# A decoder block in fp32: the context product from two packed transposes in two matmuls, with new instruction orders for the second half

## The chip, the cores and the metric

One core of a Trainium2 chip runs the whole program. The metric is device time in microseconds (us) of one execution, here the median of three runs. The core has a matrix engine (PE), whose weight loads have a row of their own in the profile (PEld), a vector engine (DVE), an activation engine (ACT), GpSimd (POOL) and SyncE (SP), which issues the transfers. Each engine runs its own instructions in order, and the engines wait for each other by semaphores.

## The reference

The input x is 2 x 2048 x 512, the context is 2 x 77 x 512, all fp32.

```python
x = x + _L0_attn_ref(_layernorm(x), Wq, Wk, Wv, Wo)      # linear attention: relu(rope(q)), relu(rope(k)), vk = v_pad^T k
x = x + _L0_xattn_ref(ctx_1024, _layernorm(x), W_a, W_p, V_p)
x = x + _L0_ffn_ref(_layernorm(x), rhs)                  # int8 quantised product, 512 x 512

def _L0_xattn_ref(q, c_t, W_a, W_p, V_p):                # q is the context, c_t the normalised x
    p_t = Sq * sigmoid(tanh(c_t @ W_p.T) @ V_p.T)        # a position in the context for each row
    window = clip(int(p_t) - 2 + arange(4), 0, Sq - 1)   # four context rows
    scores = qw . W_a . c_t
    gauss = exp(-square(window - p_t) / 2)
    a_t = softmax(scores) * gauss
    return a_t @ qw                                      # weights times context rows
```

The last line is what the change is about. The kernel doesn't gather the four rows. It holds the weights of a tile as a 128 x 81 matrix (77 context rows and the clipped ones beside them, zero outside the window) and multiplies that by the 81 context rows.

## The kernel before

The 4096 rows are 32 tiles of 128 rows (`NT = 32`), 16 for each batch element. The first half (steps `a_step`) computes q, k and the sums for the linear attention, up to about 290 us of the span. Then comes a passage (`seam`), and then the second half (`b_step(i)`, i from 2 on), which carries each tile through three residual sums. The order of the instructions on each engine is written by hand: `b_step` of each engine calls one function after another, each for a tile of its own lag. There is no loop on the chip and no scheduler, and the only links between engines are the semaphores that these functions wait for and raise. After the last tile has entered, the same `b_step` runs on with those calls left out whose tile doesn't exist.

An fp32 value is multiplied as a high part (the fp32r rounding of it) and a low part (the rest). `product` (L1216 on) issues three matmuls for each chunk of 128: high by high, high by low, low by high. The steps of a tile t that the text names:

- PE: `qn_transposes` (L1406, four transposes into bank 0), `attention_product` (L1224, bank 1, 12 matmuls), `x1_transposes` (L1427), `score_product` (L1438), `att_transpose` (L1447, one transpose of the 128 x 81 weights into bank 4), `context_product` (L1224 into bank 5, 3 matmuls over 81 partitions), `integer_transposes` (L1468), `last_product` (L1482), `keep_warm` (L1489, matmuls whose result nobody reads, in the last steps only).
- DVE: `first_sum` (L1021), `second_sum` (L1096), `attention` (L1083, weights from exponent, 1/sum and gauss), `attT_lo` and `qT_lo` (both through `split_lo`, L795), `denominators` (L1001), `row_maximum` (L1101), `context_lo` (L795, once per batch element, in the passage), `k_lo` (L885), `last_output` (L1120, L1123).
- ACT: `attT_out` and `qT_hi` (through `split_hi`, L472), `context_hi` (L472, in the passage), `last_norm` (L707), `quantise` (L715), `integers_out` (L722), `row_scale` (L729).
- POOL: `head_products` (L405), `normalise_q` (L414), `norm_scale` (L325, L327), `column_scales` (L424), `output` (L431).

Of the kernel before, what the change touches and what calls it, by code (L numbers as in the profile page):

```python
# [21 lines left out]
P = 128  # L22
# [15 lines left out]
def decoder_kernel(nc, x, x_T, ctx_nat, ctx_T, wq, wk, wv, wo, wa_T, wp_T, v_p, rhs_T, rope, positions,  # L38
# [3 lines left out]
    CW = ctx_nat.shape[1]  # L42
    CP = ctx_T.shape[3]
    SQ = ctx_nat.shape[1] - 2 * WINDOW
# [11 lines left out]
    with ExitStack() as ctx:  # L56
# [6 lines left out]
        def sem(name):  # L63
# [13 lines left out]
        cv = sb("cv", [CW, B, D], F32)  # L77
# [4 lines left out]
        pos_s = sb("pos_s", [P, 3, CW], F32)  # L82
        vp_s = sb("vp_s", [P, PH], F32)
# [42 lines left out]
        cvh, cvl = R[0:CW, 2], R[0:CW, 3]  # L126
        aTh, aTl = (R[0:CW, 4, n, 0:2 * P].rearrange("p (s n) -> p s n", s=2) for n in range(2))
# [3 lines left out]
        att = wsum[:, 0, 0:2 * CW].rearrange("p (s n) -> p s n", s=2)  # L131
        gau = wsum[:, 0, 2 * CW:4 * CW].rearrange("p (s n) -> p s n", s=2)
        junk = wsum[:, 0, 4 * CW:4 * CW + PH]
# [17 lines left out]
        expd = psAT[:, P:P + CW]  # L151


        w_in = {n: sem(f"in_{n}") for n in
                (*(f"{w}{c}" for w in ("wq", "wk") for c in range(DC)), "wv", "wo", "wa", "wp", "vp", "rhs", "rope", "pos", "mask", "id", "cT", "cn")}
# [50 lines left out]
        def run(a_step, seam, b_step, first, last):  # L206

            for i in range(FIRST, NT):
                a_step(i)
            seam()  # L210
            for i in range(first, NT + last):
                b_step(i)

# [9 lines left out]
        LATE = NT - 2  # L223
        FIRST = 4
# [8 lines left out]
        def _(sp):  # L233
# [34 lines left out]
            def a_step(i):  # L268
# [7 lines left out]
                if i == T - 2:  # L276
                    load(wv_s[:, :, :], chunked(wv), "wv")
                    load(mask_s[:, :], head_mask, "mask")
                    load(wo_s[:, :, :], chunked(wo), "wo")
                    load(cv[:, :, :], ctx_nat.rearrange("b n d -> n b d"), "cn")  # L280
                    load(pos_s[:, :, :], positions, "pos")
                    load(vp_s[:, :], v_p.broadcast_to([P, PH]), "vp")
# [8 lines left out]
            def store(t):  # L291
# [3 lines left out]
                else:  # L295
                    sp.wait_ge(s["outd_set"], t - LATE + 1)
                    sp.dma_start(out_t[t], xin[:, t % 2, :]).then_inc(stored[t % 2], 16)
# [7 lines left out]
            run(a_step, lambda: None, b_step, -2, 7)  # L305
# [5 lines left out]
        def _(pool):  # L311
# [121 lines left out]
            def b_step(i):  # L433
                if has(i, -3):
                    head_products(i + 3)
                if has(i, 3):
                    norm_scale(3, i - 3, 0, "y8_set", i - 3 - 3)
                if has(i, 0):
                    norm_scale(2, i, 0, "e_set", i - 3)
                if has(i, 6) and i - 6 < LATE:  # L440
                    column_scales(i - 6)
                if has(i, -3):
                    normalise_q(i + 3)
                if has(i, 6) and i - 6 < LATE:
                    output(i - 6)

            def seam():
                k_rope(NT - 1)
                q_rope(NT - 2)
# [3 lines left out]
                head_products(0)  # L453
                head_products(1)
                normalise_q(0)
                head_products(2)
                normalise_q(1)
                head_products(3)
                normalise_q(2)
                head_products(4)  # L460
                normalise_q(3)
                norm_scale(2, 0, 0, "e_set", 0)
                norm_scale(2, 1, 0, "e_set", 0)
                normalise_q(4)

            run(a_step, seam, b_step, 2, 6)


        @block.scalar
        def _(act):  # L470
# [154 lines left out]
            def context_hi(n):  # L625
# [3 lines left out]
                split_hi(cvh[:, n, :], cv[:, n, :], "cvh_set")  # L629
# [64 lines left out]
            def attT_out(t):  # L694
# [4 lines left out]
                split_hi(aTh[:, t % 2, :], psAT[0:CW, 0:P], "aTh_set")  # L699
# [31 lines left out]
            def b_step(i):  # L731
                if has(i, 2):
                    distances(i - 2)
                if has(i, 1):
                    score_scale(i - 1)
                if has(i, 2):
                    gauss(i - 2)
                if has(i, 2):
                    exponent(i - 2)
                if has(i, 5):  # L740
                    quantise(i - 5)
                if has(i, 1):
                    hidden(i - 1)
                if has(i, 4):
                    last_norm(i - 4)
                if has(i, -2):
                    qT_hi(i + 2)
                if has(i, 0):
                    x1T_out(i)
                if has(i, 1):  # L750
                    half_tanh(i - 1)
                if has(i, 2):
                    attT_out(i - 2)
                if has(i, 1):
                    position(i - 1)
                if has(i, 6) and i - 6 < LATE:
                    row_scale(i - 6)
                if has(i, 5):
                    integers_out(i - 5)

            def seam():
                k_hi(NT - 1)
                m_hi(0, 0, psX)
# [5 lines left out]
                m_hi(0, 3, psQ)  # L769
                context_hi(0)  # L770
                qT_hi(0)
                ksum_out(1, psQ)
                m_hi(1, 0, psY[0])
                qT_hi(1)
                m_hi(1, 1, psY[1])
                m_hi(1, 2, psY[2])
                context_hi(1)
# [3 lines left out]
                qT_hi(2)  # L781
                hidden(0)
                qT_hi(3)
                x1T_out(1)
                half_tanh(0)
                score_scale(0)
                position(0)

            run(a_step, seam, b_step, 2, 6)


        @block.vector
        def _(dve):
# [283 lines left out]
            def attention(t):  # L1077
# [5 lines left out]
                dve.scalar_tensor_tensor(att[:, t % 2, :], expd, sm_[:, t % 4, 6:7], gau[:, t % 2, :],  # L1083
                                         ALU.mult, ALU.mult).then_inc(s["a_set"], 1)

            def attT_lo(t):
# [4 lines left out]
                split_lo(aTl[:, t % 2, :], psAT[0:CW, 0:P], aTh[:, t % 2, :], "aTl_set")  # L1091
# [25 lines left out]
            def last_output(t):  # L1117

                dve.wait_ge(s["P8_done"], t + 1)
                dve.scalar_tensor_tensor(xin[:, t % 2, :], psF[:, :], sm_[:, t % 4, 10:11], rsb[:, :],  # L1120
                                         ALU.mult, ALU.mult).then_inc(s["yd_set"], 1)
                dve.wait_ge(s["yd_set"], t - LATE + 1)
                dve.tensor_tensor(xin[:, t % 2, :], q_x[:, t, :], xin[:, t % 2, :], ALU.add)\  # L1123
                    .then_inc(s["outd_set"], 1)

            def b_step(i):
                if has(i, 2):
                    above_window(i - 2)
                if has(i, -2):
                    inverse_denominators(i + 2)  # L1130
                if has(i, 2):
                    below_window(i - 2)
                if has(i, 5):
                    quant_scale(i - 5)
                if has(i, 2):
                    best_score(i - 2)
                if has(i, 5):
                    inverse_scale(i - 5)
                if has(i, 4):
                    norm_bias(3, i - 4, 0)  # L1140
                if has(i, 2):
# [7 lines left out]
                if has(i, 0):  # L1149
                    statistics(2, i, "x1_set")  # L1150
# [4 lines left out]
                if has(i, 1):  # L1155
                    hidden_sum(i - 1)
                if has(i, 3):
                    mean_variance(3, i - 3, "normed3")
                if has(i, 0):
                    mean_variance(2, i, "e_set")  # L1160
                if has(i, 4):
                    row_maximum(i - 4)
                if has(i, -3):
                    denominators(i + 3)
                if has(i, 2):
                    attT_lo(i - 2)
                if has(i, -2):
                    qT_lo(i + 2)

            def seam():  # L1170
                m_lo(0, 0, psX)
                k_lo(NT - 1)
                k_add(NT - 1)
                q_centre(NT - 1)
                q_mul(NT - 1)
                m_lo(0, 1, psT)
                last_y_out(2)
# [417 lines left out]
```

## Time and profile before

| | us |
|---|---|
| median of 3 runs | 537.98 |
| lowest and highest | 537.11, 538.75 |
| the profiled execution | 535.96 |
| its span | 533.8 |

| engine | busy us | share of the span |
|---|---|---|
| PE | 525.4 | 98% |
| DVE | 458.1 | 86% |
| PEld | 426.1 | 80% |
| POOL | 412.2 | 77% |
| ACT | 289.4 | 54% |

The granted TensorE clock is full (1.00) throughout. In the timelines a row begins with its start in us from the start of the span, then its length. Matmuls overlap: a row's length holds the fill and the drain of the array, so what a group of matmuls costs its engine is read from start to start, not from lengths.

### The profile page before, as it was taken

How to read it: one execution, taken by the hardware profiler on the slowest of the kernel's cores; microseconds unless marked ns; L12 is line 12 of the kernel's file. 1: busy time of each engine (PE TensorE's matmuls, PEld its weight loads, DVE VectorE, ACT ScalarE, POOL GpSimd, SP SyncE). 2: the span in 40 equal slices, each digit the busy share in tenths (PEclk: the TensorE clock that was granted, in tenths of full speed). 3: DMA queues.
4: the chain of work that ended last, by engine and by line, in shares of the span. 5: the costliest groups of instructions: out<-in, count | busy, mean ns of one | idle time of the engine just before them, and what ended most of it. 6: DMA issues, size and time to landing. Idle time of an engine off the chain costs nothing. (4 is left out here: it accounts for less than half of the span.)

```text
span 533.8 us, 9513 instructions
## 1 busy us (share of the span) xinstructions
PE 525.4 (98%) x2634; PEld 426.1 (80%) x2649; DVE 458.1 (86%) x1096; ACT 289.4 (54%) x681; POOL 412.2 (77%) x517
## 2 busy tenths in 40 slices
PE   8999999999999999999999999999999999999986
PEld 7788888888878888888887788888888888888852
DVE  6898989888788769889886789999999999999895
ACT  7334343343463523343323546777777777777784
POOL 2788887877476867887865645799999999999675
PEclk9999999999999999999999999999999999999999
DMA  7246121227121211121100011122222222222112
GB/s 275 85 131 211 55 80 40 78 69 252 40 79 41 79 41 56 64 79 41 59 21 20 5 57 56 45 75 70 75 80 80 80 79 82 80 80 80 61 60 99
DMA packets 24207, 41.89 MB, mean 78 GB/s; under 512 B 4025, under 2 KB 4409, under 8 KB 24155
## 3 DMA queue, kind: packets, MB, share of 16 engines
q1 hardware_dynamic: 24155, 41.30, 23.8%
q8 instruction: 21, 0.34, 0.3%
q14 instruction: 31, 0.25, 0.2%
HBM read 32.90 MB, written 8.39 MB: 77 GB/s over the span
## 5 line engine op out<-in xcount | busy, mean ns | idle before, releaser
L1224 PE MATMUL bank<-wqh,R 128*128 128x512 f32 x384 | 131.6, 404 | 0.0
L1224 PE MATMUL bank<-wkh,R 128*128 128x512 f32 x384 | 130.3, 401 | 0.3 <-DVE wkl L795 0.3
L1224 PE MATMUL bank<-R 128*128 128x512 f32 (+1 forms) x480 | 121.3, 393 | 1.5 <-DVE R L795 1.5
L1224 PEld LDWEIGHTS bank<-R 128*128 128x128 f32 (+1 forms) x480 | 89.9, 188 | 23.3 <-DVE R L795 2.7
L1224 PEld LDWEIGHTS bank<-wqh,R 128*128 128x128 f32 x384 | 72.4, 188 | 17.0 <-DVE F L833 0.4
L1224 PEld LDWEIGHTS bank<-wkh,R 128*128 128x128 f32 x384 | 72.2, 188 | 17.1 <-issue 0.8
L341 POOL TENSOR_TENSOR R<-yo,R 128x512 fp32r<-128x512 f32 x32 | 41.6, 1298 | 55.5 <-ACT R L472 55.5
L472 ACT ACTIVATE R<-yo 128x512 fp32r<-128x512 f32 x32 | 20.2, 632 | 115.5 <-PE bank L1224 114.6
L1224 PE MATMUL bank<-wkl,R 128*128 128x512 f32 x192 | 75.9, 396 | 0.0
L1224 PE MATMUL bank<-wql,R 128*128 128x512 f32 x192 | 75.9, 395 | 0.0
L331 POOL TENSOR_TENSOR F<-F 128x256 f32<-128x256 f32 x64 | 57.7, 902 | 11.7 <-DVE F L833 8.3
L333 POOL TENSOR_TENSOR F<-F 128x256 f32<-128x256 f32 x64 | 59.1, 923 | 0.0
L327 POOL TENSOR_TENSOR st<-st,consts 128x1 f32<-128x1 f32 x96 | 52.7, 549 | 7.5
L820 DVE SCALAR_TENSOR_TENSOR bank<-wsum,st,bank 128x512 f32<-128x512 f32 x64 | 47.8, 747 | 6.7 <-PE bank L1224 5.5
L831 DVE SCALAR_TENSOR_TENSOR F<-bank,st,rope_s 128x512 f32<-128x512 f32 x64 | 48.0, 750 | 1.1
L833 DVE SCALAR_TENSOR_TENSOR F<-bank,st,rope_s 128x512 f32<-128x512 f32 x64 | 47.5, 743 | 0.0
L1438 PE MATMUL bank<-gw,F 128*128 128x182 f32 x256 | 44.8, 317 | 0.0
L1438 PEld LDWEIGHTS bank<-gw,F 128*128 128x128 f32 x256 | 41.8, 189 | 2.8
L801 DVE BATCH_NORM_STATS2 bn<-q_x 128x6 f32<-128x512 f32 x64 | 43.5, 680 | 0.0
L424 POOL TENSOR_TENSOR wv_s<-wv_s,rsb 128x512 f32<-128x512 f32 x30 | 38.6, 1287 | 6.0 <-ACT wv_s L729 5.8
L801 DVE BATCH_NORM_STATS2 bn<-xin 128x6 f32<-128x512 f32 x32 | 22.2, 694 | 24.3 <-DMA xin<-in_x 24.2
L1224 PEld LDWEIGHTS bank<-wkl,R 128*128 128x128 f32 x192 | 36.3, 189 | 8.2 <-issue 0.2
(130 smaller groups left out, 1064.1 us busy)
## 6 DMA issues: line engine op xcount, KB each, us to landing
xin<-in_x SPq DMA_DIRECT2D x64, 256.0 KB, 2.7
yo<-in_x_T SPq DMA_DIRECT2D x32, 256.0 KB, 2.8
out<-yo SPq DMA_DIRECT2D x30, 256.0 KB, 2.0
q_x<-in_wk SPq DMA_DIRECT2D x4, 256.0 KB, 3.3
q_x<-in_wq SPq DMA_DIRECT2D x4, 256.0 KB, 5.2
q_x<-in_rhs_T SPq DMA_DIRECT2D x1, 1024.0 KB, 5.7
q_x<-in_wa_T SPq DMA_DIRECT2D x1, 1024.0 KB, 8.1
wv_s<-in_wv SPq DMA_DIRECT2D x1, 1024.0 KB, 5.8
```

Of the source, the lines that this page charges most:

```text
L327: pool.tensor_tensor(v[:, 3:4], v[:, 2:3], consts[:, 1:2], ALU.pow).then_inc(s[f"rstd{n}"], 1)
L331: pool.tensor_tensor(halves(r)[:, :, 0, :], halves(t1)[:, :, 0, :], halves(t2)[:, :, 1, :], ALU.subtract).then_inc(s[add1], 1)
L333: pool.tensor_tensor(halves(r)[:, :, 1, :], halves(t2)[:, :, 0, :], halves(t1)[:, :, 1, :], ALU.add).then_inc(s[add], 1)
L341: pool.tensor_tensor(xTl[:, t % 2, :], xt[:, t % 2, :], f32(xTh[:, t % 2, :]), ALU.subtract)\
L424: pool.tensor_tensor(y9, y8, rsb[:, :], ALU.mult).then_inc(s["y9_set"], 1)
L472: act.activation(dst, src, ACT.Copy).then_inc(s[name], 1)
L801: dve.bn_stats([bn1, bn2, bn3][n - 1][:, :], src).then_inc(s[f"bn{n}_done"], 1)
L820: dve.scalar_tensor_tensor(ps[:, :], wsum[:, n, :], st[:, 0, t % 4, 0:1], ps[:, :], ALU.mult, ALU.subtract).then_inc(s[set_], 1)
L831: dve.scalar_tensor_tensor(heads(t1), heads(ps[:, :]), st[:, 0, t % 4, 3:4], over_heads(rope_s[:, 0, t % T]), ALU.mult, ALU.mult)
L833: dve.scalar_tensor_tensor(heads(t2), heads(ps[:, :]), st[:, 0, t % 4, 3:4], over_heads(rope_s[:, 1, t % T]), ALU.mult, ALU.mult).then_inc ...
L1224: last = pe.matmul(ps, a(c), m(c), start=opens and c == 0 and k == 0, stop=closes and c == n - 1 and k == 2)
L1438: last = pe.matmul(psS[:, 0:GW], cT[:, t % 2, c * P:(c + 1) * P], gw[:, t // T, c, :], start=c == 0, stop=c == DC - 1)
```

## The change

The context product. Before, the weights of a tile are transposed once into 81 partitions, split into high and low, and multiplied in three matmuls that use 81 of 128 partitions each. The three products have 3 x 81 = 243 rows to sum over. After it, these 243 rows lie in two stacks. DVE writes the weights twice side by side (128 x 162). PE transposes two pieces of it, 122 columns each, into one bank. ACT rounds both to fp32r, and DVE subtracts a row's rounding by a factor of -1 or 0 for each partition (`sign_s`), so that some partitions hold the high part and others the low part. Two matmuls, over 121 and 122 partitions, then give the product. The context rows are brought into the same stacks once per batch element: `ctx_nat` arrives in both stackings, the second of them (`cx`) into the buffer `ysb` after the kv product of the second batch element has read it (SP waits for `kvt_mm`).

The orders. `b_step`, `seam` and a new `drain`, which writes out the last steps by hand, stand in a new order on PE, DVE, ACT and POOL. Steps 2 to 29 run as `b_step`, the rest is `drain`. The two last output tiles are now summed into `q_x` in place of `xin`.

```diff
-        cvh, cvl = R[0:CW, 2], R[0:CW, 3]
-        aTh, aTl = (R[0:CW, 4, n, 0:2 * P].rearrange("p (s n) -> p s n", s=2) for n in range(2))
+        va, vb = R[0:AH, 2], R[0:AH, 3]
+        cvx = ysb[0:AH, 0:B, :]
+        aT = R[0:AH, 4, :, 0:2 * P].rearrange("p s (a n) -> p s a n", a=2)
...
+                if i == -1:
+                    sp.wait_ge(s["kvt_mm"], B)
+                    load(cvx, ctx_nat[:, 1].rearrange("b n d -> n b d"), "cx")
...
-                split_hi(cvh[:, n, :], cv[:, n, :], "cvh_set")
+                act.activation(va[:, n, :], cv[:, n, :], ACT.Copy)
+                act.wait_ge(w_in["cx"], 16)
+                split_hi(vb[:, n, :], cvx[:, n, :], "cvh_set")
...
-                split_hi(aTh[:, t % 2, :], psAT[0:CW, 0:P], "aTh_set")
+                split_hi(aT[:, t % 2], attT, "aTh_set")
...
-                split_lo(cvl[:, n, :], cv[:, n, :], cvh[:, n, :], "cvl_set")
+                dve.scalar_tensor_tensor(vb[:, n, :], f32(vb[:, n, :]), sign_s[0:AH, 1:2], cvx[:, n, :],
+                                         ALU.mult, ALU.add).then_inc(s["cvl_set"], 1)
...
-                dve.scalar_tensor_tensor(att[:, t % 2, :], expd, sm_[:, t % 4, 6:7], gau[:, t % 2, :],
+                dve.scalar_tensor_tensor(att[:, t % 2, :].rearrange("p (a n) -> p a n", a=2),
+                                         expd.unsqueeze(1).broadcast_to([P, 2, CW]), sm_[:, t % 4, 6:7],
+                                         gau[:, t % 2, :].unsqueeze(1).broadcast_to([P, 2, CW]),
                                          ALU.mult, ALU.mult).then_inc(s["a_set"], 1)
...
-                split_lo(aTl[:, t % 2, :], psAT[0:CW, 0:P], aTh[:, t % 2, :], "aTl_set")
+                dve.scalar_tensor_tensor(aT[:, t % 2], f32(aT[:, t % 2]), sign_s[0:AH, 0:1], attT, ALU.mult, ALU.add)\
+                    .then_inc(s["aTl_set"], 1)
...
-                pe.transpose(psAT[0:CW, 0:P], att[:, t % 2, :], id_s[:, :]).then_inc(s["P5_done"], 1)
+                pe.transpose(attT[:, 0, :], att[:, t % 2, 0:AH], id_s[:, :])
+                pe.transpose(attT[:, 1, :], att[:, t % 2, 2 * CW - AH:2 * CW], id_s[:, :]).then_inc(s["P5_done"], 1)
...
-                product(psW[:, :], lambda _: aTh[:, t % 2, :], lambda _: aTl[:, t % 2, :],
-                        lambda _: cvh[:, n, :], lambda _: cvl[:, n, :], 1).then_inc(s["P6_done"], 1)
+                pe.matmul(psW[:, :], aT[0:3 * CW - AH, t % 2, 0, :], va[0:3 * CW - AH, n, :], start=True, stop=False)
+                pe.matmul(psW[:, :], aT[:, t % 2, 1, :], vb[:, n, :], start=False, stop=True).then_inc(s["P6_done"], 1)
```

PE in the steady part of the second half. Before (bank5 is the context product, bank3 the scores, bank0 and bank2 the transposes of qn and x1, bank7 the last product, bank6 the integers, bank4 the transposed weights, bank1 the attention product):

```order
L1224 MATMUL bank5<-R 128x512 x3
L1438 MATMUL bank3<-gw,F 128x182 x4
L1406 MATMUL bank0<-id_s,F 128x128 x4
L1427 MATMUL bank2<-id_s,q_x 128x128 x4
L1482 MATMUL bank7<-rq,wo_s 128x512 x4
L1468 MATMUL bank6<-id_b,wo_s 128x128 x4
L1447 MATMUL bank4<-id_s,wsum 81x128
L1224 MATMUL bank1<-wkh,R 128x512
```

PE at the same place after:

```order
L1648 MATMUL bank5<-R 128x512
L1649 MATMUL bank5<-R 128x512
L1628 MATMUL bank3<-gw,F 128x182 x4
L1673 MATMUL bank7<-rq,wo_s 128x512 x4
L1596 MATMUL bank0<-id_s,F 128x128 x4
L1617 MATMUL bank2<-id_s,q_x 128x128 x4
L1637 MATMUL bank4<-id_s,wsum 122x128
L1638 MATMUL bank4<-id_s,wsum 122x128
L1659 MATMUL bank6<-id_b,wo_s 128x128 x4
L1414 MATMUL bank1<-wkh,R 128x512
```

One matmul into bank5 is gone, one transpose into bank4 is new, the last product stands ahead of the transposes of qn, and the weights' transposes ahead of the integers'.

DVE at the turn from one step to the next. Before (wsum<-F is the denominators, R<-bank4 the low part of the weights, R<-bank0 that of qn, bank3 the window's edge):

```order
L1083 SCALAR_TENSOR_TENSOR wsum<-bank4,sm_,wsum 128x81
L801 BN_STATS bn3<-q_x 128x6
L1043 ISA wsum,sm_<-bank3,vp_s 128x100
L1043 ISA sm_ 128x1
L811 BN_AGGR st<-bn3 128x2
L811 BN_AGGR st<-bn2 128x2
L1101 TENSOR_REDUCE sm_<-wv_s 128x1
L1001 TENSOR_REDUCE wsum<-F 128x16
L795 TENSOR_TENSOR R<-bank4,R 81x128
L795 TENSOR_TENSOR R<-bank0,R 128x512
L1049 SCALAR_TENSOR_TENSOR bank3<-pos_s,sm_,bank3 128x81
```

DVE at the same place after:

```order
L1181 SCALAR_TENSOR_TENSOR wsum<-bank4,sm_,wsum 128x162
L896 BN_STATS bn3<-q_x 128x6
L1141 ISA wsum,sm_<-bank3,vp_s 128x100
L1141 ISA sm_ 128x1
L896 BN_STATS bn2<-q_x 128x6
L906 BN_AGGR st<-bn3 128x2
L890 TENSOR_TENSOR R<-bank0,R 128x512
L1202 TENSOR_REDUCE sm_<-wv_s 128x1
L1191 SCALAR_TENSOR_TENSOR R<-R,sign_s,bank4 122x256
L1147 SCALAR_TENSOR_TENSOR bank3<-pos_s,sm_,bank3 128x81
```

The weights are written 162 wide. The low part of qn now comes before the row maximum, the low part of the weights (now 122 x 256) behind both, and the denominators have moved to a place ahead of the first sum.

PE at the end of the program. Before (bank7 is the last product, bank6 the integers of the next tile, bank0 the keep-warm matmuls):

```order
L1482 MATMUL bank7<-rq,wo_s 128x512 x4
L1489 MATMUL bank0<-rq,id_b 128x512 x3
L1468 MATMUL bank6<-id_b,wv_s 128x128 x4
L1489 MATMUL bank0<-rq,id_b 128x512 x3
L1482 MATMUL bank7<-rq,wo_s 128x512 x4
L1489 MATMUL bank0<-rq,id_b 128x512 x3
L1468 MATMUL bank6<-id_b,wo_s 128x128 x4
L1489 MATMUL bank0<-rq,id_b 128x512 x3
L1482 MATMUL bank7<-rq,wo_s 128x512 x4
```

PE at the end after:

```order
L1673 MATMUL bank7<-rq,wo_s 128x512 x4
L1659 MATMUL bank6<-id_b,wv_s 128x128 x4
L1680 MATMUL bank0<-rq,id_b 128x512 x6
L1673 MATMUL bank7<-rq,wo_s 128x512 x4
L1659 MATMUL bank6<-id_b,wo_s 128x128 x4
L1680 MATMUL bank0<-rq,id_b 128x512 x3
L1673 MATMUL bank7<-rq,wo_s 128x512 x4
```

The three keep-warm matmuls between a last product and the next tile's integers are gone. Those between the integers and their last product are six for tile 30 and three, as before, for tile 31.

## Rows read from the trace of the kernel before

**Rows 1.** Page, section 1: busy us, share of the span, instructions.

```profile
PE 525.4 (98%) x2634; PEld 426.1 (80%) x2649; DVE 458.1 (86%) x1096; ACT 289.4 (54%) x681; POOL 412.2 (77%) x517
```

**Rows 2.** Windows: stretch, its us, busy us of PE, PEld, DVE, ACT, POOL, clock, DMA.

```profile
400.00:450.00 50.00, 49.79 (x295) 41.26 (x298) 46.04 (x163) 38.55 (x110) 45.31 (x59) 1.00 0.26 83
510.00:520.00 10.00, 8.16 (x46) 4.79 (x46) 9.16 (x40) 9.81 (x29) 8.29 (x13) 1.00 0.13 50
```

**Rows 3.** Timeline of PE, a little over one tile: start, us, line, operation.

```profile
400.40 0.60 PE L1427 MATMUL bank<-id_s,q_x 128*128 128x128 f32 x4
400.83 1.03 PE L1482 MATMUL bank<-rq,wo_s 128*128 128x512 bf16 x4
401.70 0.39 PE L1468 MATMUL bank<-id_b,wv_s 128*128 128x128 bf16 x4
401.92 0.29 PE L1447 MATMUL bank<-id_s,wsum 128*81 128x128 f32 x1
...
402.28 0.40 PE L1224 MATMUL bank<-wql,R 128*128 128x512 f32 x1
...
404.86 0.87 PE L1224 MATMUL bank<-R 81*128 81x512 f32 x3
405.56 1.40 PE L1438 MATMUL bank<-gw,F 128*128 128x182 f32 x8
406.80 0.60 PE L1406 MATMUL bank<-id_s,F 128*128 128x128 f32 x4
407.24 0.60 PE L1427 MATMUL bank<-id_s,q_x 128*128 128x128 f32 x4
```

**Rows 4.** Timeline of DVE: its only wait in a tile, twice.

```profile
405.13 0.69 DVE L1021 TENSOR_TENSOR q_x<-xin,bank 128x512 f32<-128x512 f32 x1 [0.56 <-PE bank L1224]
...
411.97 0.69 DVE L1021 TENSOR_TENSOR q_x<-xin,bank 128x512 f32<-128x512 f32 x1 [0.57 <-PE bank L1224]
```

**Rows 5.** Groups by line and form, 260 to 515 us: busy us, mean ns.

```profile
L1083 DVE SCALAR_TENSOR_TENSOR wsum<-bank,sm_,wsum 128x81 f32<-128x81 f32 x31 | 8.9, 288 | 0.0
L795 DVE TENSOR_TENSOR R<-bank,R 81x128 fp32r<-81x128 f32 x30 | 8.6, 286 | 1.3 <-ACT R L472 1.1
L820 DVE SCALAR_TENSOR_TENSOR bank<-wsum,st,bank 128x512 f32<-128x512 f32 x6 | 4.5, 748 | 1.5 <-PE bank L1224 1.5
L885 DVE SCALAR_TENSOR_TENSOR R<-F,R 128x512 fp32r<-128x512 f32 x3 | 4.3, 1445 | 0.7 <-ACT R L505 0.7
L795 DVE TENSOR_TENSOR R<-cv,R 81x512 fp32r<-81x512 f32 x2 | 2.0, 988 | 0.1
```

**Rows 6.** Timeline of POOL in the same tile: its two waits.

```profile
408.26 0.19 POOL L325 TENSOR_TENSOR st<-st,consts 128x1 f32<-128x1 f32 x1 [0.23 <-DVE st L811]
...
410.10 1.29 POOL L424 TENSOR_TENSOR wv_s<-wv_s,rsb 128x512 f32<-128x512 f32 x1 [0.24 <-ACT wv_s L729]
```

**Rows 7.** Timeline of PE in the passage: the kv product of the second batch element.

```profile
293.88 3.73 PE L1378 MATMUL bank<-ysb,wv_s 128*128 128x128 f32 x32
```

**Rows 8.** Page, section 6: a large transfer, its KB and us to landing.

```profile
q_x<-in_wa_T SPq DMA_DIRECT2D x1, 1024.0 KB, 8.1
```

**Rows 9.** Timelines of PE and ACT: context product behind the last attention product, and last norm of tile 31.

```profile
507.01 0.87 PE L1224 MATMUL bank<-R 81*128 81x512 f32 x3
...
524.28 0.81 ACT L707 ACTIVATE wv_s<-q_x,st 128x512 f32<-128x512 f32 x1
```

**Rows 10.** The chain that ended last: start, us, what.

```profile
527.25 0.65 PE bank L1489 x3
527.89 0.22 PE bank L1468 x4
528.12 0.65 PE bank L1489 x3
...
530.67 0.69 DVE xin L1123
```

**Rows 11.** Windows, DVE alone, from the last attention product to its last instruction.

```profile
507.00:531.40 24.40, 19.09 (x59) 1.00 0.21 76
```

More of the change, by code:

```diff
@@ L204, in f32, with run @@
             return ap.bitcast(F32)
-        def run(a_step, seam, b_step, first, last):
+        def run(a_step, seam, b_step, first, drain):
             for i in range(FIRST, NT):
@@ L210, in run @@
             seam()
-            for i in range(first, NT + last):
+            for i in range(first, LAST):
                 b_step(i)
+            drain()
         def has(i, lag):
@@ L303, in b_step, with drain @@
                     load_b(i + 2)
-            run(a_step, lambda: None, b_step, -2, 7)
+                if i == -1:
+                    sp.wait_ge(s["kvt_mm"], B)
+                    load(cvx, ctx_nat[:, 1].rearrange("b n d -> n b d"), "cx")
+            def drain():
+                for t in range(LAST - 7, NT):
+                    store(t)
+            run(a_step, lambda: None, b_step, -2, drain)
             for n in range(2):
@@ L780, in seam, with drain @@
                 x1T_out(0)
-                qT_hi(2)
+                qT_hi(3)
                 hidden(0)
-                qT_hi(3)
+                score_scale(0)
                 x1T_out(1)
                 half_tanh(0)
-                score_scale(0)
                 position(0)
-            run(a_step, seam, b_step, 2, 6)
+                distances(0)
+            def drain():
+                exponent(NT - 4)
+                gauss(NT - 4)
+                last_norm(NT - 6)
+                hidden(NT - 3)
+                half_tanh(NT - 3)
+                attT_out(NT - 4)
+                score_scale(NT - 3)
+                position(NT - 3)
+                distances(NT - 3)
+                row_scale(NT - 8)
+                quantise(NT - 6)
+                x1T_out(NT - 2)
+                gauss(NT - 3)
+                exponent(NT - 3)
+                integers_out(NT - 7)
+                last_norm(NT - 5)
+                hidden(NT - 2)
+                integers_out(NT - 6)
+                score_scale(NT - 2)
+                attT_out(NT - 3)
+                half_tanh(NT - 2)
+                position(NT - 2)
+                x1T_out(NT - 1)
+                row_scale(NT - 7)
+                distances(NT - 2)
+                quantise(NT - 5)
+                gauss(NT - 2)
+                exponent(NT - 2)
+                hidden(NT - 1)
+                last_norm(NT - 4)
+                half_tanh(NT - 1)
+                score_scale(NT - 1)
+                integers_out(NT - 5)
+                position(NT - 1)
+                attT_out(NT - 2)
+                distances(NT - 1)
+                quantise(NT - 4)
+                row_scale(NT - 6)
+                exponent(NT - 1)
+                gauss(NT - 1)
+                last_norm(NT - 3)
+                attT_out(NT - 1)
+                row_scale(NT - 5)
+                integers_out(NT - 4)
+                quantise(NT - 3)
+                last_norm(NT - 2)
+                row_scale(NT - 4)
+                integers_out(NT - 3)
+                quantise(NT - 2)
+                last_norm(NT - 1)
+                integers_out(NT - 2)
+                row_scale(NT - 3)
+                quantise(NT - 1)
+                integers_out(NT - 1)
+            run(a_step, seam, b_step, 2, drain)
         @block.vector
@@ L1214, in _ @@
+            run(a_step, seam, b_step, 2, drain)
         @block.tensor
@@ L1493, in b_step @@
                     score_product(i - 1)
+                if has(i, 6):
+                    last_product(i - 6)
                 if has(i, -2):
@@ L1543 @@
+            run(a_step, seam, b_step, 2, drain)
 def kernel(x, ctx_1024, L0_attn_Wq, L0_attn_Wk, L0_attn_Wv, L0_attn_Wo, L0_xattn_W_a, L0_xattn_W_p,
```

356 lines of the change are left out of this document (252 added, 104 removed).

## The prediction, made before the changed kernel ran

> **What bounds the kernel now.** I read the busy shares first: PE 98%, DVE 86%, POOL 77%, ACT 54% [rows 1]. A 98% says little by itself, since the lengths of matmuls overlap, so I next read the windows. In the steady second half PE is busy 49.79 of 50 us, while DVE has 46.04 and POOL 45.31; only between 510 and 520 us does PE fall to 8.16 of 10, and there ACT has 9.81 and DVE 9.16 [rows 2]. So there are two regimes: PE sets the pace up to the last attention product, whose end is the start of the context product at 507.01 [rows 9], and after it chains through all engines do, for 24.35 us until DVE's last instruction ends at 530.67 + 0.69 = 531.36 [rows 10]. The last store lands 2.4 us later, at 533.8.
>
> The timeline of PE gives the price of each step, from start to start. One tile takes 407.24 - 400.40 = 6.84 us. In it the x1 transposes take 0.43, the last product 0.87, the integers 0.22, the context product 405.56 - 404.86 = 0.70, the scores 1.24, the qn transposes 0.44 [rows 3]. No row shows PE idle there. On DVE the timeline has one wait in each tile, for PE's attention product, of 0.57 us [rows 4]: DVE's own work is 6.84 - 0.57 = 6.27 us a tile. POOL waits 0.23 + 0.24 us [rows 6], so it has 6.37 us.
>
> **The change, part by part.** All sums are made against the profiled execution, 535.96 us with a span of 533.8; the median shown is 537.98, 2.0 above it. I move both by the same number.
>
> PE, the third matmul. Three matmuls over 81 partitions take 0.70 us, 0.233 each. The eleven attention matmuls over 128 partitions from 402.28 to 404.86 take 2.58/11 = 0.235 each [rows 3], so the number of partitions doesn't matter and the two new ones cost what two old ones did. Removed: 0.234 a tile.
>
> PE, the second transpose. A group of four fp32 transposes costs 0.44 us, 0.11 each [rows 3]. The single one of the weights starts at 401.92; the attention product's second matmul starts at 402.28, 0.36 later, of which 0.235 are its first matmul: 0.125. The added one follows another of its kind, so I take 0.11, with bounds 0.10 and 0.29 (its full length, if nothing overlapped).
>
> The row of a lone transpose is 0.29 us long, and groups of four pass at 0.11 each. The Trainium skill's page "TensorE: Matmul & The Clock Gate", part "PE-mode transpose", gives about 275 ns for a transpose within a kernel; by that price the transpose would cost more than the matmul it saves, and PE would lose 0.04 us a tile. The trace agrees with it on the length and not on the pace.
>
> PE, the order of a step. The last product, the qn and x1 transposes, the weights' and the integers' stand in another order. Each waits for something made one step earlier, so I cost the order at nothing. PE's period becomes 6.84 - 0.234 + 0.11 = 6.72 us. Tiles 0 to 27 have their context product ahead of the last attention product: 28 x 0.124 = 3.5 us.
>
> DVE, what hides and what doesn't. `attention` writes 162 elements in place of 81, the low part of the weights 256 in place of 128, now as a scalar_tensor_tensor. The two rows with a PSUM operand, 288 ns for 81 elements and 748 ns for 512, give 1.07 ns an element [rows 5]. So attention goes from 0.288 to 0.37 (+0.09) and the low part from 0.286 to 0.748 - 256 x 1.07 = 0.475 (+0.19). DVE's work becomes 6.27 + 0.28 = 6.55 us against PE's 6.72. The slack shrinks from 0.57 to 0.17 us. This is the thin place. The upper bound for the low part comes from the one row of such an operation with fp32r output, 1445 ns for 512 elements, which reads two SBUF tensors [rows 5]; half of it is about 0.83 us, +0.54. I take the PSUM rows, because the new operation reads the transposed weights from PSUM as they do.
>
> Can DVE use all of its slack? I walked one step. Counted from the end of attention product i, the scores end at 0.47 + 1.24 = 1.71, the last product at 2.58, the qn transposes at 3.02; then ACT rounds them, by about 3.8. DVE would come to the low part of qn at about 3.5, so it waits 0.3 us there, then has 3.15 us of work to the next first sum and starts it 0.24 us after PE's product has ended. From then on it waits less at the first place. Nothing on PE waits for the first sum before the x1 transposes, 0.47 + 1.24 + 0.87 + 0.44 = 3.0 us on. So DVE may run late by 0.2 us in each step without PE noticing. POOL keeps 6.72 - 6.37 = 0.35 us; the wider rounding on ACT (about 0.1 us) lies in its idle time (38.55 busy of 50) [rows 2].
>
> The passage. PE's instructions there are the same in number; only their order differs, and in it I find two places where PE may stand. The low part of k of tile 31 now follows q's three DVE operations of tile 31 in place of preceding them, and y's last sum waits for it: I take 0.1. The two `context_lo` become scalar_tensor_tensors between SBUF tensors, 1.445 in place of 0.988 us [rows 5], and stand ahead of the low part of qn of tile 2, for which the transposes of tile 3 wait: I take 0.5. Together +0.6, bounds 0 and +1.5. The stacked context is only fetched after the kv product; that product starts at 293.88 [rows 7] and now about 0.44 later, since the first qn transposes pass it. ACT comes to it after some 4 us more work. I cost it at nothing.
>
> The end. `drain` calls the attention product of tile 31 ahead of the last product of tile 25 and the integers of tile 26, which used to stand before it: 0.87 + 0.22 = 1.1 us earlier. These two then lie where PE has holes (8.16 of 10 busy, keep-warm matmuls included) [rows 2]: -1.1 us, bounds -1.1 and 0. From that point DVE has 19.09 us of work in 24.35 [rows 11] and the new orders add four wider low parts and attentions, 1.0 us, to it. I followed the chain of last norm, row maximum, scale and quantisation, which has one buffer: last norms fall 11, 14 and 17.3 us after that point in the new order. Before, that of tile 31 starts at 524.28, 17.3 us after 507.01 [rows 9]. No gain up to there. Behind it three keep-warm matmuls of 0.65 us stand between the last product of tile 30 and the integers of tile 31, on the chain that ended last [rows 10], and these are gone: -0.7 us (bounds -1.5 and +1: the other wait may simply come up behind it).
>
> Sum: -3.5 + 0.6 - 1.1 - 0.7 = -4.7 us. The profiled execution would take 531.3 us, the median 537.98 - 4.7 = 533.3.
>
> **The rivals.**
>
> A. DVE becomes the bound. The walk leaves it 0.17 us. If it waits 0.1 us more in a step than I found, or its two wider operations cost 0.38 together, the period is 6.80 in place of 6.72 and the steady gain 28 x 0.04 = 1.1 us. For it: DVE is busy 46 of 50 us already [rows 2]. Against it: its waits are for products that PE ends long before. Time: -1.1 + 0.6 - 1.1 - 0.4 = -2.0, so 536.0.
>
> B. The order costs where I took nothing: ACT stands for the late context load, in front of the k sums which the first x1 transposes need. The one row of a long transfer is 8.1 us for twice the size [rows 8]. If half a megabyte took 6 us it would land about 2 us late and PE would stand as long: -4.7 + 2 = -2.7, so 535.3.
>
> C. The second transpose isn't overlapped and costs its whole 0.28 us. PE then gains nothing: 28 x (0.28 - 0.234) = +1.3, and + 0.6 - 1.1 - 0.7 gives +0.1: 538.1. Against it speak the groups of four [rows 3]. This is the skill's price for a transpose on the page named above, in its part "PE-mode transpose"; the pace in the rows doesn't bear it out.
>
> D. Slower than before: the low part of the weights costs what its SBUF kin does, 0.83 us. DVE's work is then 6.27 + 0.09 + 0.54 = 6.90 us a tile, and DVE sets the pace. 28 x 0.06 = +1.7, four of them more in the end +1.4, the passage +0.6, the new end -1.1 - 0.4: +2.2, so 540.2. It decides from 0.57 us of added DVE work on, since up to there the old wait covers it. For it: one row of that form. Against it: that row reads two SBUF tensors while POOL works on SBUF too, and the PSUM rows agree with each other.
>
> E. The new orders win more than I can see: the passage without its 0.6 and an end shorter by another 1 us, 531.7.
>
> **How the numbers follow.** The forecast 0.64 (its own range 532.2 to 534.8), A 0.15, B 0.05, C 0.03, D 0.05, E 0.08. 0.3% of 538 is 1.6 us, about what these runs can tell from no change: faster means below 536.4. Faster: 0.64 + 0.05 + 0.08 and most of A (0.10) = 0.87; slower: D and a little of C, 0.05; the rest, 0.08, is the same. The range leaves out half of E below and C and D above: 531.6 to 536.3.
>
> **What would show it.** PE's tile should be 6.72 us from scores to scores, with 0.47 for the context product and 0.22 to 0.24 for the two transposes. The low part of the weights should be near 0.48 us and attention near 0.37. DVE's wait for the attention product should be nearly gone, replaced in part by one for ACT's rounding of qn, and PE should show no idle time between 320 and 500 us. In the passage I expect a wait of PE on DVE ahead of a qn transpose near 309 us. The last attention product should end near 502.5 us, and DVE's last instruction about 24 us later. A period of 6.80 or more with PE waiting for DVE would show A or D; PE standing near 305 us behind ACT would show B. I am wrong altogether if the steady half doesn't shrink, for two thirds of the gain lie there.

## The result: 1.9% slower, with a faster tile

| | before | after |
|---|---|---|
| median | 537.05 us (6 runs) | 546.95 us (6 runs) |
| ratio after / before | | 1.0188, 95% interval 1.0175 to 1.0200 |
| span of the profiled execution | 533.8 us | 545.7 us |

I had forecast 533.3 us with a range of 531.6 to 536.3. The time went up by 9.9 us, so the prediction missed both the size and the sign. The page of after, its busy shares and the clock in 40 slices:

```profile
PE 526.6 (96%) x2637; PEld 425.8 (78%) x2652; DVE 464.5 (85%) x1096; ACT 296.1 (54%) x683; POOL 412.2 (76%) x517
...
PEclk9999999999899999999999979999999999999999
```

PE is busy for about as long as before, 526.6 us against 525.4 [rows 1]. So nearly all of the added time is idle time of PE, and it lies near the two slices whose clock is below 9. The three longest waits of PE (who waited, for whom, us, times, longest):

```profile
PE bank L1617 <- ACT ksb L648: 6.9, 1, 6.9
PE bank L1414 <- DVE F L928: 2.3, 1, 2.3
PE bank L1414 <- DVE wkl L890: 1.3, 1, 1.3
```

Each is one wait, not something that happens in every tile. To see which part of the program each costs, I cut both timelines at the same instructions of PE:

| stretch (start of the named instruction) | before us | after us | difference |
|---|---|---|---|
| span's start to the M product behind the last y sum | 292.16 | 296.88 | +4.72 |
| to the first context product | 26.88 | 36.76 | +9.88 |
| to the context product of tile 27 | 181.58 | 179.10 | -2.48 |
| to that of tile 28 (behind the last attention product) | 6.39 | 6.24 | -0.15 |
| to the end of DVE's last instruction | 24.35 | 24.21 | -0.14 |
| to the span's end | 2.44 | 2.51 | +0.07 |

The sum is +11.9 us, the difference of the two spans; it is larger than the 9.9 us between the medians, since the profiled execution of after (547.54 us) was the slowest of its six, and that of before (535.96) below all six. So the steady half did what it should. Two places, which have no part in the steady tile, lost 14.6 us. About one of these lies in the first 20 us, PE's wait for `wkl` above, on loads that the change doesn't touch; it differs between kernels with the same loads there (0.3 us in the kernel before, 1.4 in pad_cx and 0.3 in sign_in_mask below, which is as slow as after) and so explains nothing.

**The passage.** ACT's timeline there:

```profile
307.90 0.62 ACT L665 ACTIVATE R<-cv 122x512 fp32r<-122x512 f32 x1
315.63 0.63 ACT L508 ACTIVATE R<-ysb 122x512 fp32r<-122x512 f32 x1 [7.10 <-DMA ysb<-in_ctx_nat]
316.16 0.58 ACT L648 ACTIVATE ksb<-bank 128x512 f32<-128x512 f32 x1
```

ACT stands 7.10 us for the late context load. Behind it is the k sum, which frees the bank for the x1 transposes, and PE stands for that one:

```profile
316.89 1.09 PE L1617 MATMUL bank<-id_s,q_x 128*128 128x128 f32 x4 [6.94 <-ACT ksb L648]
317.77 1.06 PE L1596 MATMUL bank<-id_s,F 128*128 128x128 f32 x4
```

SP's timeline has the issue of that load:

```profile
303.31 0.26 SPq L241 DMA_DIRECT2D ysb<-in_ctx_nat  x1
```

From 303.31 to 315.63 are 12.3 us for 488 KB. Windows over the wait and behind it (stretch, its us, busy PE, PEld, DVE, ACT, POOL, clock, DMA share, GB/s):

```profile
312.00:315.00 3.00, 0.00 (x0) 0.00 (x0) 0.00 (x0) 0.00 (x0) 0.00 (x0) 0.93 0.13 51
316.00:320.00 4.00, 3.11 (x11) 2.44 (x11) 3.31 (x4) 3.87 (x8) 2.27 (x2) 0.50 0.00 0
```

Every engine is idle, nothing but this load is moving, and the share of the 16 DMA engines is 0.13, what two of them give when they are busy all the time. That row points at the cause. The second window shows a further cost. After the idle stretch the granted clock is 0.50, the lower of its two levels (1.2 GHz), and four transposes take 0.88 us from start to start in place of 0.44.

**The first half.** SP's timeline behind the first context load:

```profile
119.71 0.41 SPq L241 DMA_DIRECT2D cv<-in_ctx_nat  x1
120.16 7.71 SPq L241 DMA_DIRECT2D sign_s<-in_row_sign  x1
127.92 0.59 SPq L241 DMA_DIRECT2D pos_s<-in_positions  x1
```

The issue of the next load takes 7.71 us. The x tile that DVE needs next is issued behind it. The kernel before (first line) issues it at 128.05, after (second line) at 129.84:

```profile
128.05 0.33 SPq L241 DMA_DIRECT2D xin<-in_x  x1
129.84 0.62 SPq L247 DMA_DIRECT2D xin<-in_x  x1
```

That is only 1.8 us later, but DVE has the tile at 139.10, 9.3 us after its issue, and PE waits for DVE:

```profile
139.10 0.69 DVE L896 BATCH_NORM_STATS2 bn<-xin 128x6 f32<-128x512 f32 x1 [4.80 <-DMA xin<-in_x]
```

```profile
145.91 0.50 PE L1414 MATMUL bank<-wqh,R 128*128 128x512 f32 x1 [2.33 <-DVE F L928]
```

The transfers between 110 and 170 us (KB each, median us from issue to landing) have 2.5 us for such a tile and 17.4 us for the 1 KB of signs, which so lands at about 137.6. In the window just before DVE goes on, the DMA share and the GB/s are again those of the late context load by itself:

```profile
xin<-in_x SPq DMA_DIRECT2D x5, 256.0 KB, 2.5
sign_s<-in_row_sign SPq DMA_DIRECT2D x1, 1.0 KB, 17.4
```

```profile
135.00:138.00 3.00, 3.00 (x14) 2.44 (x13) 0.00 (x0) 0.00 (x0) 0.00 (x0) 1.00 0.14 49
```

So most of the delay isn't the held issue. What fits these rows is that two engines were still working off the context load, and that the tile's share on these two stood behind it. The trace doesn't list transfers by engine, so that last step is argued and not shown.

### The profile page after: what moved, and what is told of

It reads as the page before. It is cut to its first block, busy times and chain, and to the rows that moved or that the text cites. A ratio compares the mean times of both kernels' runs of the same rounds, so it can differ in the third digit from the quotient of the medians.

```text
span 545.7 us, 9524 instructions
## 1 busy us (share of the span) xinstructions
PE 526.6 (96%) x2637; PEld 425.8 (78%) x2652; DVE 464.5 (85%) x1096; ACT 296.1 (54%) x683; POOL 412.2 (76%) x517
## 4 chain that ended last, share of the span: by engine, by line
PE 83%; DMA 5%; DVE 5%; issue 2%; SPq 2%; POOL 2%; ACT 1%; DVEq 0%; POOLq 0%; ACTq 0%
PE bank L1414 60%; PE bank L1628 6%; PE bank L1673 4%; PE bank L1617 2%; PE bank L1596 2%; DMA ysb<-in_ctx_nat 2%; SPq L241 2%; DMA xin<-in_x 2%; PE bank L1568 1%; PE bank L1648 1%; PE bank L1649 1%; PE bank L1659 1%; PE bank L1583 1%; DMA q_x<-in_wk 1%; POOL wv_s L438 1%
## 5 line engine op out<-in xcount | busy, mean ns | idle before, releaser
L1414 PE MATMUL bank<-R 128*128 128x512 f32 x384 | 93.6, 393 | 0.0
L1414 PEld LDWEIGHTS bank<-R 128*128 128x128 f32 x384 | 72.5, 189 | 16.9 <-issue 0.9
L428 POOL TENSOR_TENSOR F<-q_x,wsum 128x512 f32<-128x512 f32 x32 | 33.6, 1050 | 20.9 <-DVE wsum L1106 20.9
```

Of the source, the lines that this page charges most:

```text
L428: pool.tensor_tensor(qn[:, t % 2, :].rearrange("p (h n) -> p h n", h=HEADS), q_x[:, t, :].rearrange("p (h n) -> p h n", h=HEADS), den[:, 1 ...
L1414: last = pe.matmul(ps, a(c), m(c), start=opens and c == 0 and k == 0, stop=closes and c == n - 1 and k == 2)
```

## The experiments

My theory after the result: a load over 122 partitions (2 x 61) runs on two of the 16 DMA engines, and both losses come from that. Rivals: the cx load is late by its place alone; the loss of the first half comes from the load of 8 bytes a partition (`sign_s`), whose issue is the long one. All kernels of a group were timed with the kernel before beside them.

### Padding each load: pad_both, pad_cx, pad_cn

```diff
-        "ctx_nat": ctx[:, split, :],
+        "ctx_nat": np.pad(ctx[:, split, :], ((0, 0), (0, 0), (0, P - split.shape[1]), (0, 0))),
...
-                    load(cvx, ctx_nat[:, 1].rearrange("b n d -> n b d"), "cx")
+                    load(ysb[:, 0:B, :], ctx_nat[:, 1].rearrange("b n d -> n b d"), "cx")
```

`cv` becomes 128 partitions high. `pad_cx` keeps cn at `ctx_nat[:, 0, 0:AH]`, `pad_cn` keeps cx at 122.

> The stacked context is padded from 122 to 128 rows, so that both of its loads (cn in the first half, cx in the passage) cover 128 partitions; all else is the changed kernel. Theory (shape): a load over 122 partitions runs on two of the 16 DMA engines. The cx load then lands about 4 us after its issue in place of 12.3, ACT does not wait for it, PE's 6.9 us wait and the low clock behind it go, and so does the starved stretch at 135 to 150 us: about 533.5 to 534.5 us. Rival (late issue): the cx load is late because it is issued only after the kv product, whatever its shape; ACT still waits 5 us or more for it and the time is 541 or more. Rival (sign load): the first half keeps its loss of about 3.5 us, since the load of 8 bytes a partition is still there: 537 to 538.

> Only the cx load covers 128 partitions, cn stays at 122. Theory (shape): the wait in the passage goes (about 9.5 us with the low clock), the loss in the first half stays: about 537.5 us. Rival (late issue): 544 or more, with ACT still waiting for the load.

> Only the cn load covers 128 partitions, cx stays at 122. Theory (shape): SP's issue behind cn no longer takes 7.7 us, the x tiles of the first half come in time, PE does not wait near 145 us: about 543.3 us, the passage unchanged with its 6.9 us wait. Rival (sign load): nothing changes in the first half, 547 us, and the issue of the sign load still takes over 5 us.

| kernel | median us | ratio to before | interval |
|---|---|---|---|
| pad_both | 533.68 | 0.9946 | 0.9931 to 0.9960 |
| pad_cx | 537.13 | 1.0014 | 1.0001 to 1.0026 |
| pad_cn | 542.19 | 1.0104 | 1.0089 to 1.0119 |

All three came out near their theory (pad_cn 1.1 us below it). In pad_cx PE's wait of 2.3 us in the first half is still there and that of the passage is gone; in pad_cn it is the other way round, with 6.7 us in the passage. With both padded the cx load lands 4.1 us after its issue, from pad_both's list of transfers:

```profile
ysb<-in_ctx_nat SPq DMA_DIRECT2D x1, 512.0 KB, 4.1
```

5% more bytes arrive in a third of the time. The window over most of this load has a DMA share of 0.76, in place of 0.13:

```profile
300.00:302.00 2.00, 2.00 (x12) 1.69 (x11) 0.36 (x1) 0.00 (x0) 2.00 (x2) 1.00 0.76 250
```

ACT's timeline shows no wait left in front of it:

```profile
303.36 0.62 ACT L665 ACTIVATE R<-cv 122x512 fp32r<-122x512 f32 x1
303.88 0.62 ACT L508 ACTIVATE R<-ysb 122x512 fp32r<-122x512 f32 x1
```

and SP's timeline shows the sign load, still 8 bytes a partition, issued in 0.57 us:

```profile
119.87 0.51 SPq L241 DMA_DIRECT2D cv<-in_ctx_nat  x1
120.42 0.57 SPq L241 DMA_DIRECT2D sign_s<-in_row_sign  x1
```

Both rivals fall with that: neither the place of the cx load nor the sign load has changed. Against after's 546.95 the cx load alone is worth 9.8 us (pad_cx), the cn load alone 4.8 (pad_cn), together 13.3.

### The sign load taken away: sign_in_mask

```diff
-                    load(sign_s[:, :], row_sign, "sign")
-                    load(mask_s[:, :], head_mask, "mask")
+                    load(mask_a[:, :], head_mask, "mask")     # 128 + 2 columns
```

> The load of the signs (8 bytes a partition) is gone; the signs are two more columns of the head mask. Both context loads stay at 122 partitions. Theory (shape): the queue is held by cn on two engines, so the load behind it (positions) now takes the long issue in place of the signs, and the time stays at 546.5 to 547.5 us. Rival (sign load): the first half wins its 3.5 us back, 543.4 us.

Measured 546.84 us, ratio 1.0188 (1.0164 to 1.0212): no change against after. SP's timeline has the same stand in front of another load:

```profile
119.65 0.43 SPq L241 DMA_DIRECT2D cv<-in_ctx_nat  x1
120.12 7.64 SPq L241 DMA_DIRECT2D pos_s<-in_positions  x1
```

The instruction with the long issue is not the cause; the load in front of it is.

### The shape put into the kernel before: before_cn122

```diff
-        "ctx_nat": ctx[:, ext, :],
+        "ctx_nat": np.pad(ctx[:, ext, :], ((0, 0), (0, 122 - len(ext)), (0, 0))),
```

> The kernel before with one edit: its context load covers 122 partitions in place of 81, the added rows are read by nobody. Theory (shape): 122 partitions run on 2 engines, 81 on 9, so this alone brings the loss of the first half: SP's next issue is held for about 7 us, DVE waits for x, PE stands 2 to 3 us near 145 us: 539.5 to 541 us. Rival (the loss in the first half needs the changed kernel's other loads): 537 us.

Measured 541.07 us, ratio 1.0077 (1.0058 to 1.0095): +4.5 us for 41 rows that nobody reads. Its rows are those of after: SP's next issue takes 7.59 us and DVE waits for x.

```profile
120.78 7.59 SPq L235 DMA_DIRECT2D pos_s<-in_positions  x1
```

```profile
139.91 0.70 DVE L801 BATCH_NORM_STATS2 bn<-xin 128x6 f32<-128x512 f32 x1 [4.97 <-DMA xin<-in_x]
```

### Another number of partitions: pad124

```diff
-(0, P - split.shape[1])
+(0, 124 - split.shape[1])
```

> The stacked context is padded to 124 rows in place of 128 (124 = 4 x 31). Theory (shape, by divisors): a load over 124 partitions runs on 4 engines, the DMA share while it is alone is about 0.25, and the cx load lands 6.5 to 7.5 us after its issue (12.3 at 122 partitions, 4.1 at 128). ACT comes to it 5 us after the issue, so PE waits about 1.5 us there and the time is 535 to 536.5 us. Rival (padding as such, or a size near 128): it lands after about 4 us as at 128 and the time is 533.7.

Measured 540.44 us, ratio 1.0069 (1.0042 to 1.0096). The time was missed by 4 us, the share was not. In the windows, the last us before the load lands:

```profile
309.00:310.00 1.00, 0.00 (x0) 0.00 (x0) 0.00 (x0) 0.00 (x0) 0.00 (x0) 1.00 0.26 100
```

0.26 of 16 is four engines, twice after's. The load takes 8.6 us (its issue starts at 302.19, ACT goes on at 310.75) where I expected 7, and PE waits 3.2 us. In the first half PE still waits 2.0 us. There the two issues behind cn take 1.23 and 2.07 us and not 7.7, and the x tile is issued at 128.12, as early as in the kernel before; DVE waits for it all the same:

```profile
128.12 0.33 SPq L247 DMA_DIRECT2D xin<-in_x  x1
```

```profile
137.85 0.69 DVE L896 BATCH_NORM_STATS2 bn<-xin 128x6 f32<-128x512 f32 x1 [3.79 <-DMA xin<-in_x]
```

So the loss of the first half doesn't need the held issue; a tile issued in time took 9.7 us. And padding as such doesn't decide: the three sizes 122, 124 and 128 give 12.3, 8.6 and 4.1 us for the cx load and 546.95, 540.44 and 533.68 us for the kernel, with bytes that differ by 5%.

The Trainium skill's page "DMA: Bandwidth & Descriptors", section "Why a DMA increments its semaphore by 16 and not by 1", states the rule: a transfer is spread over the largest number of engines, at most 16, that divides the slowest dimension of both its sides, which makes 2 for 122, 4 for 124 and 16 for 128. The shares 0.13 and 0.26 agree with it, and 0.76 for 128 rows is 12 of the 16 engines in the mean of that window, more than any smaller divisor of 128 would give. The same rule gives 9 for before's 81 rows; no run here measured that load by itself.

### Orders alone and product alone: orders_only, product_only

`orders_only` is the changed kernel with the old product (one transpose, three matmuls, one context load). `product_only` is the kernel before with the new product and padded loads; on ACT and DVE `context_hi` and `context_lo` are moved behind the load they now wait for:

```diff
-                context_hi(0)
                 qT_hi(0)
                 ksum_out(1, psQ)
...
                 m_hi(1, 2, psY[2])
+                context_hi(0)
                 context_hi(1)
```

> The new orders of all engines with the old context product (one transpose, three matmuls over 81 partitions, one load of the context). Theory: the tile stays at 6.84 us, the passage costs PE about 0.4 us more than before, the end is 0.6 us shorter: 536.3 to 536.9, no change that can be measured. Rival: the orders carry the gain of the padded kernel, 534 us or less.

> The new context product with padded loads and the old orders, but context_hi and context_lo moved behind the loads that they now wait for. Theory: the tile is 6.73 us, 0.10 less than before, which is 2.6 to 2.8 us over the second half; passage and end as before, with up to 0.5 us lost to the wider operations on DVE: 533.8 to 534.6. Rival: the old order of DVE has too little room (its work grows by 0.25 us a tile), PE waits for it in each tile, and the time is 536 or more.

| kernel | median us | ratio to before | interval | tile us |
|---|---|---|---|---|
| orders_only | 537.27 | 1.0011 | 1.0002 to 1.0021 | 6.87 |
| product_only | 532.83 | 0.9929 | 0.9914 to 0.9944 | 6.68 |
| pad_both | 533.68 | 0.9946 | 0.9931 to 0.9960 | 6.74 |

The last column is the mean over 21 steady tiles; it is 6.84 in the kernel before. The product carries the whole gain, and both expectations were a little off: orders_only is 0.4 us above its range, product_only 1.0 below it, with a tile of 6.68 us where I expected 6.73. The new orders carry none: orders_only is a little above before, and product_only is 0.85 us below pad_both, though the intervals of these two overlap. The tile shows it without noise. Context product to context product in orders_only:

```profile
495.79 0.87 PE L1398 MATMUL bank<-R 81*128 81x512 f32 x3
...
502.66 0.87 PE L1398 MATMUL bank<-R 81*128 81x512 f32 x3
```

That is 6.87 against 6.84 before [rows 3]. In product_only, where PE's step has the old order, 397.90 to 404.59:

```profile
397.90 0.40 PE L1474 MATMUL bank<-R 121*128 121x512 f32 x1
...
404.59 0.40 PE L1474 MATMUL bank<-R 121*128 121x512 f32 x1
```

Between these two it is 6.69 us, against 6.74 in pad_both. My rival that DVE would hold PE up in each tile of the old order falls too: DVE still waits for PE there, 0.23 us a tile (0.57 before).

### PE's old step in the changed kernel: pad_oldstep

```diff
-                if has(i, 6):
-                    last_product(i - 6)
                 if has(i, -2):
                     qn_transposes(i + 2)
                 if has(i, 0):
                     x1_transposes(i)
-                if has(i, 2):
-                    att_transpose(i - 2)
+                if has(i, 6):
+                    last_product(i - 6)
                 if has(i, 5):
                     integer_transposes(i - 5)
+                if has(i, 2):
+                    att_transpose(i - 2)
```

> The padded changed kernel, with the order of PE's steady step as before (last product and integers behind the qn and x1 transposes, the weights' two transposes last), and on ACT the rounding of qn and the x1 copy moved ahead of the row scale to match; passage and end as in the changed kernel. Theory: the new order of PE's step costs about 0.04 us a tile by itself (6.73 against 6.69 and 6.87 against 6.84 in the kernels so far), so the tile is 6.69 us and the time 1.0 us below the padded kernel: 532.4 to 533.0. Rival: the difference of the tiles comes from another place (DVE's or ACT's order), the tile stays at 6.73 and the time at 533.7.

Measured 532.99 us, ratio 0.9939 (0.9917 to 0.9962); its runs spread widely, so the median settles nothing. The timeline does: the same matmul of two tiles in a row stands at 400.97 and 407.64.

```profile
400.97 0.39 PE L1414 MATMUL bank<-wql,R 128*128 128x512 f32 x1
...
407.64 0.39 PE L1414 MATMUL bank<-wql,R 128*128 128x512 f32 x1
```

These two are 6.67 us apart; the mean over 21 tiles is 6.68, as in product_only, against 6.74 in pad_both. With PE's step (and ACT's, to match) turned back, the tile falls by 0.05. The new step costs PE 0.03 (orders_only against before) to 0.05 us a tile with nothing waited for; in it fp32 and bf16 work alternates once more than in the old one. Whether the alternation is what costs, I didn't try.

### The end: product_tail

```diff
-                    keep_warm(1 if i == NT + 1 else 3)
+                    keep_warm(1 if i == NT + 1 else 3 if i == NT + 2 else 0)
```

This is `product_only` without the keep-warm matmuls between the last products of tiles 29 and 30 and the integers of tiles 30 and 31.

> The new product with padded loads and the old orders, less the keep-warm matmuls between the last products of tiles 29 and 30 and the integers of tiles 30 and 31. Theory (these six stand on the chain that ends last): the last product of tile 31 starts 0.65 us earlier, time 532.1 to 532.4 against 532.8. Rival 1: ACT's integers or row scale come up right behind them and the time stays at 532.8. Rival 2: with fewer matmuls PE's clock falls in the end and the time rises by 0.5 us or more.

Measured 532.19 us, ratio 0.9920 (0.9907 to 0.9932), 0.64 below product_only. The intervals of the two ratios overlap, so the medians alone don't show it; the timeline does. From the last attention product to DVE's last instruction it takes 23.99 us (503.49 to 527.48), where product_only takes 24.62, and its mean clock is 1.00. Its median is the lowest of this study, 4.3 us below before in its own group.

## Why the prediction was wrong

**Right.** The bound: PE sets the pace of the steady half, and DVE's growth fits under it. The single terms came out close: DVE's attention at 0.35 us for 162 elements (0.37 forecast), its low part at 0.47 (0.475). DVE's wait for the attention product is gone and a wait of 0.32 us for ACT's rounding of qn has taken its place (0.3 forecast):

```profile
402.24 0.69 DVE L890 TENSOR_TENSOR R<-bank,R 128x512 fp32r<-128x512 f32 x1 [0.32 <-ACT R L508]
402.84 0.68 DVE L1202 TENSOR_REDUCE sm_<-wv_s 128x1 f32<-128x512 f32 x1
403.44 0.47 DVE L1191 SCALAR_TENSOR_TENSOR R<-R,sign_s,bank 122x256 fp32r<-122x256 f32 x1
```

The second transpose costs its pace, 0.11 us, and not its length of 0.27, so rival C is out:

```profile
401.70 0.27 PE L1637 MATMUL bank<-id_s,wsum 128*122 128x128 f32 x1
401.81 0.27 PE L1638 MATMUL bank<-id_s,wsum 128*122 128x128 f32 x1
```

Rivals A and D are out as well, since PE shows no wait on DVE between 320 and 500 us. (D's price was also miscounted: half of 1.445 us is 0.72 and not 0.83; measured was 0.47.) The passage's +0.6 is +0.54 in pad_both (27.42 against 26.88 us), though not by the parts I gave: the two `context_lo` took 0.74 and 0.88 there, not 1.445, and the one wait that shows is 0.32 us in front of the first qn transposes.

**Wrong, the step that decided: "I cost it at nothing".** I counted the late context load from its size, and took the row of a 1 MB transfer [rows 8] as the upper end for rival B: 6 us, of which PE would feel 2. It took 12.3, PE stood 6.9 us, and with the low clock behind it the price was 9.3 us (this stretch in after against the same in pad_both, 36.76 - 27.42). Rival B had the mechanism and the place and was short by a factor of nearly five. The row I took it from covers 128 partitions, the late context load covers 122. I priced a transfer by bytes where the shape sets how many engines carry it.

**Wrong, a step that wasn't there.** The sum has no term for the first half, because no instruction of its engines had changed. The context load of the first half had changed, from 81 rows to 122, and the x tiles behind it in SP's queue landed late. It cost 3.4 to 4.8 us in three comparisons (pad_cx against pad_both 3.45, after against pad_cn 4.76, before_cn122 4.5; the stall itself is 2.3 us of PE; behind it the clock is low for a while, 0.91 in the mean from 140 to 160 us in pad_cx).

**Wrong, a misread order.** "-1.1 us" for the attention product of tile 31 was never there: before, it stood behind the last product of tile 24 as well. The stretch measured -0.15, one tile's share of the new product.

**Mis-sized.** The order of PE's step "at nothing" costs about 0.05 us a tile, so 2.48 us were gained up to tile 27 and not 3.5. The end gained 0.14 in place of 0.7: the three keep-warm matmuls are gone, but PE now waits 0.5 us for the row scale ahead of the last product of tile 30. And DVE's sum of tile 30 takes 1.74 us while POOL is at work (0.69 by itself), past the moment at which the last product is done. The same sum took 1.20 us in the kernel before. That the matmuls do stand in the path in the old order, product_tail's timeline showed.

Without the DMA's shape the forecast would have been 533.3 against 533.68 for pad_both. That closeness is luck. The gain was 3.0 us there (536.67 to 533.68) and not 4.7: of the four terms one was false and two too large. It was made up for by the start, since the 537.98 us that I subtracted from lie 1.3 us above the median of before in that group.

## What to carry to other kernels

When a change alters the number of rows of a transfer, look at its factors before its bytes: pad a load so that 16 divides its partitions (128 is the case measured here), and read the DMA share while it is alone (0.13 is two engines). A load that is slow by its shape also delays what is issued behind it, even a transfer that is issued in time, so the loss shows at another transfer and another engine. The long issue behind it is a sign of the slow load and was the smaller part of the delay. The new orders, written to fit the new product, gained nothing here by themselves, so a new product and its new orders should be timed apart.

## What the runs showed of the hardware that I had not expected

- 488 KB over 122 partitions took 12.3 us, 496 KB over 124 took 8.6, 512 KB over 128 took 4.1, with nothing else changed.
- Behind the 122-partition load of the first half, SP's next issue took 7.59 to 7.82 us in four kernels, whatever that next load was, and 0.47 to 0.58 behind one of 128 in five.
- An x tile of 256 KB took 9.3 us from issue to use behind the 122-partition load and 9.7 behind the 124-partition one, where 2.5 is the median.
- After 6.9 us without work PE's granted clock was 0.50 between 316 and 320 us; about 2.4 us of the price lie on top of the wait (9.3 - 6.9), most of it lost clock: from the x1 transposes to the next qn transposes after took 6.73 us (316.89 to 323.62) and pad_both 4.52.
- A DVE sum of two SBUF tensors took 1.74 us where most of it ran beside a POOL instruction (539.99 to 541.25) and 0.69 with POOL idle, as here in after. No run isolates this:

```profile
540.07 1.74 DVE L1229 TENSOR_TENSOR q_x<-q_x,xin 128x512 f32<-128x512 f32 x1
541.73 0.74 DVE L1223 SCALAR_TENSOR_TENSOR xin<-bank,sm_,rsb 128x512 f32<-128x512 f32 x1
542.50 0.69 DVE L1229 TENSOR_TENSOR q_x<-q_x,xin 128x512 f32<-128x512 f32 x1
```
